# Four layers of a masked spectral convolution on one core: the layer loop of four engines is written out

## The chip, the cores and the metric

The kernel runs on one core of a Trainium2 chip. The metric is the device time of one execution in microseconds, as the median of several runs. The kernel before takes 2604.26 us (three runs, 2601.72 to 2605.37).

## The reference

The input x has shape (8, 8, 11, 384): batch b, node i, channel c, and 384 samples. Each of four layers adds to x a convolution of its group-normed self, with its own complex mask of shape (8, 11, 384, 384) and three vectors of parameters:

```python
def layer(x, knowledge_mask, polarization, gauss_mean, gauss_std):
    v = group_norm(x)
    sig = fft(v)
    mask = softmax(abs(knowledge_mask), axis=-2) * knowledge_mask / abs(knowledge_mask)
    sm = einsum('bics,jcst->bijct', sig, mask)
    tm = einsum('bjct,jcst->bjcs', sig, mask)
    smear = cos(pol) * irfft(sig[:, None] * sm) + sin(pol) * irfft(sig[:, :, None] * tm[:, None])
    mix = exp(-0.5 * ((corr - gauss_mean) / gauss_std) ** 2)
    return x + sum(mix * smear + (1 - mix) * v[:, :, None], axis=2) / N
```

`corr` is the mean over samples of the correlation of two nodes. Layers follow each other: the group norm of a layer needs all channels of the layer before.

## The kernel before, in words

A layer is a head and 88 steps: 11 channels c, in each 8 nodes j. A step handles one mask tile (384x384 complex, 1152 KB), and its parts are spread over five engines that run a few steps apart from each other:

- SP loads the tiles (line 323) and sends a small product z on a round trip through DRAM, once for two steps: `z_rows<-zrow` (line 349) out and `zspread<-z_rows` (line 354) back. SP's program is one straight line before and after.
- ACT squares the tile (line 402), takes a reciprocal magnitude as Ln and Exp (lines 409, 411) and the exponentials (line 417).
- POOL adds squares of real and imaginary part (line 493), makes the weights (lines 499, 501), scales the signal (line 508) and sums the products over j (line 515).
- PE transposes (line 630) and multiplies (lines 670, 694), and in between turns z (line 677).
- DVE makes magnitudes and their maximum (line 888), masks the tile in two orders (lines 900 to 910), copies z out of PSUM (lines 917, 918), and multiplies z by the product of PE (line 932: `acc` at j = 0, `prod` at the others).

Between two layers stands the head: DVE totals the statistics (`gtot`, line 1060), PE and ACT turn them into mean and deviation, and the first signal is transformed. It is a chain through all engines.

Every engine has its own instruction stream, and semaphores tie them together. A semaphore counts up over the whole run, so what a step waits for grows from step to step and from layer to layer. In the kernel before, the 88 steps are written out by Python, but the layers are a loop on each of PE, ACT, POOL and DVE: `with eng.Fori(0, LAYERS) as l`. What is waited for is then an expression of the loop's register, and a register instruction works it out ahead of the wait. Two lines show both kinds of waits of such a place, in `products` of DVE:

```python
eng.wait_ge(sm_psum, past(t + 1))
eng.wait_ge(z_loaded[p % 2], 32 * (it * 2 + p // 2 + 1))
```

Here `t` and `it` hold the register. An instruction of an engine can carry a wait of its own. Further waits stand ahead of it, on instructions that only wait or, in a loop, on register instructions; these the engine's sequencer runs, and it passes on what comes behind them only when their wait is over. At the end of the loop's body a register is counted up and a branch goes back to the body's first instruction.

`Tally` (lines 278 to 292) counts the waits of DVE for itself (`dve_done`), from the loop's register and a constant per layer.

Of the kernel before, what the change touches and what calls it, by code (L numbers as in the profile page):

```python
# [29 lines left out]
B, N, C, S = 8, 8, 11, 384  # L30
LAYERS = 4
# [78 lines left out]
def smear_layers(nc, x, masks, pols, means, stds, const_d, dft_d, idft_d, out):  # L110
    ctx = ExitStack()
    with ctx:
# [164 lines left out]

        class Tally:

            def __init__(self, per_layer):  # L280
                self.per_layer, self.base, self.n = per_layer, 0, 0

            def layer(self, l):
                self.base, self.n = self.n + l * self.per_layer, 0

            def end(self):
                assert self.n == self.per_layer, (self.n, self.per_layer)

            def next(self):

                self.n += 1
                return self.base + (self.n - 1)

        from_one = (x_kept, y_psum, Et_ready, prod_ready, sig_psum, tm_copied, sm_psum, tm_psum, acc_done,
                    xT_psum, mixB_ready, Yt_ready, t1_psum, x_final, z_stored)
# [1 line left out]
        def past(n):  # L297

            return n + 1
# [5 lines left out]
        def prologue(step):  # L305

            for g in range(-AHEAD, 0):
                step(0, g)
# [80 lines left out]
        def _(eng):  # L389
# [46 lines left out]
            def fetch_x(f, at):  # L436

                eng.wait_ge(xT_psum, past(f + 1))
                eng.wait_ge(sig_psum, past(2 * f))
                eng.activation(xT[:, :, :].rearrange("p k r -> p (k r)"), IS[:, at:at + SCH * P], ACT.Copy).then_inc(xT_ready, 1)  # L440

            def fetch_sig(fetch, it, part, at):

                eng.wait_ge(sig_psum, past(2 * fetch + part + 1))
                if part == 0:
                    eng.wait_ge(Yt_ready, past(it))
                m0, n = ((0, 2), (2, 1))[part]
                view = IS[:, at:at + n * 2 * P].rearrange("p (m r h b) -> p m r h b", m=n, r=2, h=2)
                for h, to in enumerate((sigs[0], signext)):
                    eng.activation(to[:, m0:m0 + n, BI:3 * BI].rearrange("p m (r b) -> p m r b", r=2), view[:, :, :, h, :], ACT.Copy)  # L450
                    last = eng.activation(to[:, m0:m0 + n, 0:BI], view[:, :, 1, h, :], ACT.Copy, scale=-1.0)
                    if h == 1:
                        last.then_inc(sig_taken, 1)
                    elif part == 1:
                        last.then_inc(sig_even_ready, 1)

            prologue(step)
            with eng.Fori(0, LAYERS) as l:
                done = l * 4

                eng.wait_ge(mean_psum, l + 1)
                eng.activation(mean[:, :], IS[:, 0:G], ACT.Copy, scale=1.0 / (N * C * GE)).then_inc(mean_ready, 1)
                eng.wait_ge(var_psum, l + 1)
                eng.activation(rstd[:, :], IS[:, G:2 * G], ACT.Ln, bias=gneps[:, 0:1], scale=1.0 / (N * C * GE)).then_inc(act_done, 1)
                eng.wait_ge(act_done, done + 1)
                eng.activation(rstd[:, :], rstd[:, :], ACT.Exp, scale=-0.5).then_inc(rstd_ready, 1)
                fetch_x(l * FETCHES, 512)

                eng.wait_ge(corr_ready, l + 1)
                eng.activation(mixcol[:, :, :], mixcol[:, :, :], ACT.Square).then_inc(act_done, 1)  # L470
                eng.activation(mixrow[:, :, :, :], mixrow[:, :, :, :], ACT.Square).then_inc(act_done, 1)
                eng.wait_ge(act_done, done + 3)
                eng.activation(mixcol[:, :, :], mixcol[:, :, :], ACT.Exp, scale=-0.5).then_inc(act_done, 1)
                eng.activation(mixrow[:, :, :, :], mixrow[:, :, :, :], ACT.Exp, scale=-0.5).then_inc(mix_exp, 1)
                fetch_sig(l * FETCHES, l * C, 0, 0)
                fetch_sig(l * FETCHES, l * C, 1, 512)

                for c in range(C):
                    it, fetches = l * C + c, l * FETCHES + c // 2 + 1
                    for j in range(N):  # L480
                        step(it * N, j, fetches if c % 2 == 1 else None, it,
                             fetches if c % 2 == 0 and c < C - 1 else None)
# [3 lines left out]
        def _(eng):  # L486
# [72 lines left out]
            def signal_taken(it, c, j):  # L559

                if j > 3 or c == 0:
                    return past(it * 2 * TMH)
                return past(it * 2 * TMH - 2)
# [29 lines left out]
                sum_over_j(it * N + N - 1, N - 1, it, c % 2)  # L593

            prologue(step)
            with eng.Fori(0, LAYERS) as l:

                def even_signal(fetches):
                    def scale(t, j, bursts):
                        eng.wait_ge(sig_even_ready, fetches)  # L600
                        scaled_signal(t, j, sigs[0], bursts)
                    return scale

                def odd_signal(copies):
                    def scale(t, j, bursts):
                        eng.wait_ge(sig_odd_ready, copies)
                        scaled_signal(t, j, sigs[1], bursts)
                    return scale

                def no_signal(t, j, bursts):  # L610
                    pass

                for j in range(2):
                    even_signal(l * FETCHES + 1)(l * C * N + j, j, signal_taken(l * C, 0, j))
                for c in range(C):
                    if c == C - 1:
                        following = no_signal
                    elif c % 2 == 0:
                        following = odd_signal(l * (C // 2) + c // 2 + 1)
                    else:  # L620
                        following = even_signal(l * FETCHES + c // 2 + 2)
                    channel(l, c, following)
                finish_sum((l + 1) * C)
# [3 lines left out]
        def _(eng):  # L627
# [161 lines left out]
            eng.wait_ge(params_read, 1)  # L789
            prologue(step)  # L790
            eng.wait_ge(tables_loaded, 2 * 16)
            with eng.Fori(0, LAYERS) as l:
                eng.wait_ge(gtot_ready, l + 1)
                eng.wait_ge(Et_ready, past(l * C * N + 1))
                eng.wait_ge(x_final, past(l * C))
                eng.matmul(IS[:, 0:G], con("samebatch", ALLP), gtot[:, :], start=True, stop=True).then_inc(mean_psum, 1)
                eng.wait_ge(vtot_ready, l + 1)
                eng.matmul(IS[:, G:2 * G], con("samebatch", ALLP), gtot[:, :], start=True, stop=True).then_inc(var_psum, 1)
                fetch_x(l * FETCHES, 512)
                eng.wait_ge(dchot_ready, l + 1)  # L800
                one = dc[:, :, :].rearrange("p h a -> p (h a)")
                eng.matmul(IS[:, 0:CP * N], con("samebatch", ALLP), dchot[:, :, :], start=True, stop=True)
                eng.matmul(IS[:, 96:96 + CP], con("rows2", ALLP), one, start=True, stop=True)
                eng.matmul(IS[:, 128:128 + CP * N], con("batchof", ALLP), dchot[:, :, :], start=True, stop=True)
                for u in range(TMH):
                    last = eng.matmul(IS[:, 224 + u * CP:224 + (u + 1) * CP], con(f"nodeof{u}", ALLP), one, start=True, stop=True)
                last.then_inc(nb_psum, 1)
                eng.wait_ge(nb_copied, l + 1)
                fetch_sig(l * FETCHES, 0, 0)
                fetch_sig(l * FETCHES, 1, 512)  # L810
                eng.wait_ge(sig_taken, 2 * (l * FETCHES + 1))
                turn_z(l * C * N, 0)
                eng.wait_ge(z_copied, l * C * (N // 2) + 1)
                eng.sem_inc(pe_gate, 1)

                for c in range(C):
                    it = l * C + c
                    if c % 2 == 0:
                        eng.wait_ge(sig_even_ready, l * FETCHES + c // 2 + 1)
                    else:  # L820
                        eng.wait_ge(sig_odd_ready, l * (C // 2) + c // 2 + 1)
                    for j in range(N):
                        step(it * N, j, it, c, l * FETCHES + c // 2 + 1 if c % 2 == 1 else None, c == C - 1)
                eng.wait_ge(Et_ready, past((l + 1) * C * N + 1))
                finish_smears((l + 1) * C, 0)
                finish_y((l + 1) * C, 0)
# [1 line left out]

        @block.vector
        def _(eng):  # L830
            chain = Tally(per_layer=14 + (C - 1) * 3 + 5)

            def then(ins):

# [218 lines left out]
            for a in range(0, PAIRS, PIECE):  # L1053
                statistics(ALLP, a, PIECE)
            prologue(step)
            with eng.Fori(0, LAYERS) as l:
                chain.layer(l)


                eng.tensor_reduce(gtot[:, :], gsum[:, :, :].rearrange("p c g -> p g c"),  # L1060
# [70 lines left out]
                eng.wait_ge(x_final, past(it))  # L1131
                eng.sem_inc(dve_gate, 1)
                statistics(LOW, PAIRS - 1)
                chain.end()


_PARAMS = ("knowledge_mask", "polarization", "gauss_mean", "gauss_std")
# [26 lines left out]
```

## Time and profile before

| what | value |
|---|---|
| median of 3 runs | 2604.26 us |
| profiled execution, its own time | 2613.72 us |
| its span | 2611.9 us |
| granted TensorE clock, mean | 0.977 |
| busy: PE, DVE, ACT, POOL | 90%, 82%, 88%, 82% |
| slices (40) that hold the heads of layers 2 to 4 | ACT at 4 tenths, elsewhere mostly 9 |

The profiled execution took 9.46 us more than the median of the runs. Busy shares are means over steps and heads. Register, branch and semaphore instructions do not count as busy; in the chain of waits they appear as an engine's name with a q (DVEq is DVE's sequencer), and "issue" is time for which the profile names no cause.

### The profile page before, as it was taken

What the parts mean: (1) busy time and instruction counts of PE and PEld (TensorE: products, weight loads), DVE (VectorE), ACT (ScalarE), POOL (GpSimd) and SP (SyncE); (2) the same over time, 40 slices, a digit from 0 to 9 for tenths busy, and PEclk for the clock granted to TensorE, in tenths of its full rate; (3) what the DMA queues carried; (4) which work ended last, traced back from release to release, by engine and by line L of the source; (5) the groups of instructions that cost most, each with busy time, mean ns of one, the idle gap of its engine ahead of it and who ended that gap; (6) DMA issues with size and microseconds to landing.
All of it is one profiled execution on the core that took longest, in us unless ns stands there. A gap on an engine that the chain in (4) does not pass through costs nothing.

```text
span 2611.9 us, 71763 instructions
## 1 busy us (share of the span) xinstructions
PE 2356.2 (90%) x24644; PEld 2220.3 (85%) x24644; DVE 2129.5 (82%) x5594; ACT 2288.0 (88%) x3468; POOL 2130.6 (82%) x1939
## 2 busy tenths in 40 slices
PE   3899999999699999999969999999996999999997
PEld 2898998989589989898858888989986888898897
DVE  5788888888578888888858888888886888888887
ACT  5899999999489999999949989999984999899997
POOL 2789889888488898888848888898984888888987
PEclk8999999999799999999989999999997999999999
DMA  5577677766367676766636767776663676676765
GB/s 194 186 225 217 204 221 227 224 210 209 106 210 224 213 219 215 224 212 214 213 107 215 223 195 227 220 225 214 213 211 103 221 227 200 212 224 208 220 215 160
DMA packets 291939, 535.82 MB, mean 205 GB/s; under 512 B 17128, under 2 KB 153704, under 8 KB 291432
## 3 DMA queue, kind: packets, MB, share of 16 engines
q1 hardware_dynamic: 291560, 531.00, 65.1%
q8 instruction: 210, 3.44, 0.5%
q14 instruction: 169, 1.38, 0.2%
HBM read 495.07 MB, written 35.86 MB: 203 GB/s over the span
## 4 chain that ended last, share of the span: by engine, by line
PE 26%; ACT 13%; DMA 11%; DVE 10%; issue 10%; POOL 6%; SPq 2%; DVEq 1%; POOLq 0%; ACTq 0%
PE IS L670 8%; DMA zspread<-z_rows 6%; DMA z_rows<-zrow 5%; ACT squares L402 4%; PE WR L630 4%; ACT wT L409 4%; DVE expT L888 3%; PE QT L630 3%; PE IS L630 3%; ACT expT L417 3%; PE IS L761 3%; POOL wT L499 2%; POOL qsum L493 2%; PE WR L694 2%; PE IS L785 2%
## 5 line engine op out<-in xcount | busy, mean ns | idle before, releaser
L493 POOL TENSOR_TENSOR qsum<-squares 128x1152 f32<-128x1152 f32 x357 | 753.0, 2109 | 99.5 <-ACT squares L402 99.2
L402 ACT ACTIVATE squares<-raw 128x2304 f32<-128x2304 f32 x358 | 755.7, 2111 | 2.4 <-POOL qsum L493 2.4
L417 ACT ACTIVATE expT<-expT,negk 128x384 f32<-128x384 f32 x1065 | 644.3, 609 | 76.2 <-DVE negk L891 74.1
L499 POOL TENSOR_TENSOR wT<-wT,expT 128x768 f32<-128x768 f32 x355 | 650.8, 1833 | 64.0 <-ACT expT L417 61.7
L888 DVE CUSTOM_DVE_ANT_0 expT<-QT,wT 128x384 f32<-128x384 f32 x1065 | 533.4, 550 | 97.1 <-ACT wT L411 75.1
L409 ACT ACTIVATE wT<-QT,tiny 128x1152 f32<-128x1152 f32 x356 | 433.2, 1217 | 80.9 <-PE QT L630 76.2
L670 PE MATMUL IS<-En,sig_even 128*128 128x193 f32 x2304 | 436.4, 340 | 57.2 <-DVE prod L932 39.5
L670 PEld LDWEIGHTS IS<-En,sig_even 128*128 128x128 f32 x2304 | 383.2, 194 | 86.1 <-issue 86.0
L630 PE MATMUL QT<-cst,qsum 128*128 128x128 f32 x3204 | 414.0, 275 | 22.3 <-DVE kmax L888 12.1
L411 ACT ACTIVATE wT<-wT 128x1152 f32<-128x1152 f32 x356 | 415.3, 1167 | 11.3
L630 PEld LDWEIGHTS QT<-cst,qsum 128*128 128x128 f32 x3204 | 362.6, 142 | 30.4 <-issue 24.0
L910 DVE TENSOR_TENSOR Et<-IS,wT 128x579 f32<-128x579 f32 x353 | 268.0, 759 | 121.5 <-PE IS L630 118.2
L670 PE MATMUL IS<-En,sig_odd 128*128 128x193 f32 x1920 | 347.9, 330 | 10.8 <-DVE prod L932 8.7
L630 PE MATMUL IS<-cst,raw 128*128 128x128 f32 x2118 | 304.4, 280 | 38.2 <-DVE zrow L918 37.4
L630 PEld LDWEIGHTS IS<-cst,raw 128*128 128x128 f32 x2118 | 280.9, 210 | 61.6 <-DVE zrow L918 60.9
L670 PEld LDWEIGHTS IS<-En,sig_odd 128*128 128x128 f32 x1920 | 309.4, 189 | 25.8 <-issue 25.7
L630 PE MATMUL WR<-cst,raw 128*128 128x128 f32 x2124 | 310.6, 283 | 0.0
L515 POOL TENSOR_TENSOR acc<-acc,prod 128x386 f32<-128x386 f32 x308 | 292.3, 949 | 3.8 <-DVE prod L932 3.8
L630 PEld LDWEIGHTS WR<-cst,raw 128*128 128x128 f32 x2124 | 281.8, 211 | 0.0
L630 PE MATMUL WR<-cst,wT 128*128 128x128 f32 x2124 | 247.8, 252 | 36.4 <-DVE Et L905 35.2
L900 DVE SCALAR_TENSOR_TENSOR En<-raw,WR 128x579 f32<-128x579 f32 x353 | 267.4, 758 | 6.2 <-issue 1.5
L901 DVE TENSOR_TENSOR En<-raw,WR 128x579 f32<-128x579 f32 x353 | 265.1, 751 | 0.0
(139 smaller groups left out, 3117.8 us busy)
## 6 DMA issues: line engine op xcount, KB each, us to landing
raw<-L_knowledge_mask SPq DMA_DIRECT2D x358, 1152.0 KB, 7.6
zspread<-z_rows SPq DMA_DIRECT2D x352, 193.0 KB, 3.3
z_rows<-zrow SPq DMA_DIRECT2D x352, 96.5 KB, 3.1
dft<-dft_table SPq DMA_DIRECT2D x1, 1152.0 KB, 16.8
xall<-x SPq DMA_DIRECT2D x1, 576.0 KB
out<-xall SPq DMA_DIRECT2D x1, 576.0 KB, 5.0
cst<-consts_table SPq DMA_DIRECT2D x1, 516.0 KB
xall<-x SPq DMA_DIRECT2D x1, 480.0 KB
```

The costliest lines, as they stand in the source:

```text
L402: eng.activation(squares[:, :, :], raw[:, j % RAW, :, :], ACT.Square).then_inc(squares_ready, 1)
L409: eng.activation(w, QT[:, :, 0:S], ACT.Ln, bias=tiny2[:, 0:1]).then_inc(ln_done, 1)
L411: eng.activation(w, w, ACT.Exp, scale=-0.5).then_inc(rinv_ready, 1)
L417: e = eng.activation(a, a, ACT.Exp, bias=negk[:, j % 4, k:k + 1], accum_out=zsum[:, j % 4, k:k + 1])
L493: eng.tensor_tensor(qsum[:, j % 2, :, :], v[:, :, :, 0], v[:, :, :, 1], ALU.add).then_inc(qsum_ready, 1)
L499: eng.tensor_tensor(w[:, 0:2, :], w[:, 0:2, :], e[:, 0:2, :], ALU.mult)
L515: eng.tensor_tensor(a, a, prod[:, :, :], ALU.add).then_inc(acc_done, 1)
L630: return eng.transpose(out, in_, cst[0:k, 0:k])
L670: last = eng.matmul(SM, sigs[par][:, m, (1 - ri) * BI:(3 - ri) * BI], En[:, j % 2, ri, m, :], start=(m == 0 and ri == 0), stop=(m == SCH - ...
L888: eng.tensor_tensor_reduce(expT[:, j % 2, k, :], QT[:, k, 0:S], wT[:, j % 4, k, :], 1.0, 0.0, ALU.mult, ALU.max, kmax[:, j % 4, k:k + 1]). ...
L900: eng.scalar_tensor_tensor(En[:, j % 2, 0, :, :], v[:, :, 0:HALF, 0], TINY, WN, ALU.add, ALU.mult)
L910: eng.tensor_tensor(Et[:, ETSLOT[j % N], 1, :, :], IM, w, ALU.mult).then_inc(Et_ready, 1)
```

## The change

The loops over layers become Python loops, on four engines. The operations, their order on each engine, buffers, semaphores and DMAs stay. What a wait is for becomes a constant, and the register instructions and the branch at the layer's end are no longer there. In `Tally` the count runs through.

```diff
-            def __init__(self, per_layer):
-                self.per_layer, self.base, self.n = per_layer, 0, 0
-
-            def layer(self, l):
-                self.base, self.n = self.n + l * self.per_layer, 0
-
-            def end(self):
-                assert self.n == self.per_layer, (self.n, self.per_layer)
+            def __init__(self):
+                self.n = 0
...
                 self.n += 1
-                return self.base + (self.n - 1)
+                return self.n - 1
...
-            with eng.Fori(0, LAYERS) as l:
+            for l in range(LAYERS):
...
-            chain = Tally(per_layer=14 + (C - 1) * 3 + 5)
+            chain = Tally()
...
-            with eng.Fori(0, LAYERS) as l:
-                chain.layer(l)
+            for l in range(LAYERS):
...
-                chain.end()
```

The line with `Fori` is replaced in the same way on ACT, POOL, PE and DVE. In the changed kernel a line has a number that is six or seven lower (line 932 is 926, line 1060 is 1053).

**DVE, end of a layer.** Before, the body ends with the statistics of the last channel (`m` is their last result), then a register instruction and the branch, which goes back to line 1060; the last row is passed only at the end of the program:

```order
L983 TENSOR_TENSOR scr<-scr 64x384 [waits dve_done]
L837 REGISTER_ALU
L985 TENSOR_REDUCE m<-scr 64x32 [waits dve_done]
L837 REGISTER_ALU
L1056 REGISTER_ALU [waits dve_done]
L1056 COMPARE_AND_BRANCH
L112 UNCONDITIONAL_BRANCH
```

Now, at the end of the first layer:

```order
L977 TENSOR_TENSOR scr<-scr 64x384 [waits dve_done]
L979 TENSOR_REDUCE m<-scr 64x32 [waits dve_done]
L1053 TENSOR_REDUCE gtot<-gsum 128x32 [waits dve_done]
L1056 SCALAR_TENSOR_TENSOR scr<-mean,gsum 128x192 [waits mean_ready]
L1058 SCALAR_TENSOR_TENSOR scr<-scr 128x192 [waits dve_done]
```

The total of the next layer's head follows the last statistic directly.

**DVE, a step with the copy of z and the product.** In these rows instructions that only wait are left out, and their semaphores stand with the next row. Before:

```order
L901 TENSOR_TENSOR En<-raw,WR 128x579
L914 REGISTER_ALU
L915 ISA [waits z_psum]
L917 COPY zrow<-IS 48x128 [waits z_stored]
L918 COPY zrow<-WR 48x65
L905 SCALAR_TENSOR_TENSOR Et<-WR,wT 128x579
L910 TENSOR_TENSOR Et<-IS,wT 128x579 [waits im_ready]
L929 REGISTER_ALU [waits z_loaded0,sm_psum]
L932 SCALAR_TENSOR_TENSOR prod<-IS,mixcol,zspread 128x386 [waits acc_done]
L880 RECIPROCAL zinv<-zsum 128x3 [waits szT_ready,exp_ready]
L884 REGISTER_ALU
```

(ISA at line 915 is two register operations in one instruction.) Now:

```order
L895 TENSOR_TENSOR En<-raw,WR 128x579
L911 COPY zrow<-IS 48x128 [waits z_psum,z_stored]
L912 COPY zrow<-WR 48x65
L899 SCALAR_TENSOR_TENSOR Et<-WR,wT 128x579
L904 TENSOR_TENSOR Et<-IS,wT 128x579 [waits im_ready]
L926 SCALAR_TENSOR_TENSOR prod<-IS,mixcol,zspread 128x386 [waits acc_done,sm_psum,z_loaded0]
L874 RECIPROCAL zinv<-zsum 128x3 [waits szT_ready,exp_ready]
```

The register instructions are gone. In the built program `prod` now has the wait for `acc_done` on one wait-only instruction and those for `sm_psum` and `z_loaded` together on the next; before, the three stood on three instructions, with `z_loaded` first.

In the bodies of the four loops stand 359 register instructions on PE, 406 on DVE, 147 on ACT and 220 on POOL, all of which go. Over the run, with waits and fused register operations, what a sequencer alone handles falls from 3301 to 1718 instructions on PE, from 4187 to 2236 on DVE, from 1066 to 782 on ACT and from 1628 to 1104 on POOL.

## Rows read from the trace of the kernel before

**Rows 1.** The page: busy time, and the chain that ended last by engine.

```profile
PE 2356.2 (90%) x24644; PEld 2220.3 (85%) x24644; DVE 2129.5 (82%) x5594; ACT 2288.0 (88%) x3468; POOL 2130.6 (82%) x1939
...
PE 26%; ACT 13%; DMA 11%; DVE 10%; issue 10%; POOL 6%; SPq 2%; DVEq 1%; POOLq 0%; ACTq 0%
```

**Rows 2.** Who waited for whom: total us, times, longest us.

```profile
ACT wT L409 <- PE QT L630: 76.2, 118, 1.7
DVE prod L932 <- DMA zspread<-z_rows: 66.8, 69, 2.7
DVE acc L932 <- DMA zspread<-z_rows: 47.9, 41, 3.3
PEld IS L796 <- issue: 24.0, 3, 8.2
PE IS L796 <- DVE gtot L1060: 22.6, 3, 7.6
...
DVE gtot L1060 <- issue: 9.1, 3, 3.1
```

**Rows 3.** Chain of waits, from layer 2 to layer 3: start us, us, what.

```profile
1326.74 0.02 issue
1326.77 0.56 DVE m L985
...
1327.42 0.07 DVEq L1056
1327.49 2.74 issue
...
1330.31 0.49 DVE gtot L1060
```

**Rows 4.** Chain of waits, its longest pieces: z's legs through DRAM.

```profile
561.81 5.29 DMA z_rows<-zrow
567.76 3.67 DMA zspread<-z_rows
...
1247.56 3.09 DMA z_rows<-zrow
...
2586.24 3.32 DMA zspread<-z_rows
```

**Rows 5.** Chain of waits: z lands, then a `prod` of line 932 at 668.57 us.

```profile
668.29 0.02 DVEq L924
668.31 0.05 issue
668.36 0.04 DVEq L929
668.40 0.05 issue
668.44 0.02 DVEq L931
668.46 0.10 issue
```

**Rows 6.** Chain of waits: z lands, then an `acc` of line 932 at 717.50 us.

```profile
717.34 0.05 DVEq L931
717.39 0.11 issue
```

**Rows 7.** Chain of waits: ACT's Ln behind PE's transposes, two steps.

```profile
723.33 0.04 ACTq L303
723.36 0.05 issue
723.41 1.23 ACT wT L409
...
1282.33 0.02 issue
1282.35 1.23 ACT wT L409
```

More of the change, by code:

```diff
@@ L791, in _ @@
             eng.wait_ge(tables_loaded, 2 * 16)
-            with eng.Fori(0, LAYERS) as l:
+            for l in range(LAYERS):
                 eng.wait_ge(gtot_ready, l + 1)
@@ L1055, in _ @@
             prologue(step)
-            with eng.Fori(0, LAYERS) as l:
-                chain.layer(l)
+            for l in range(LAYERS):
                 eng.tensor_reduce(gtot[:, :], gsum[:, :, :].rearrange("p c g -> p g c"),
```

## The prediction

> **What bounds the kernel now.** I read the page first, then the list of who waited for whom, then the chain of waits in order of time. The page shows no engine at its limit over the whole span: ACT is busy for 88%, PE for 90% of a modelled time, DVE and POOL for 82% [rows 1]. So the time is made of hand-overs as much as of work. In the chain PE has 26%, ACT 13%, DVE 10%, and DMA 11% [rows 1]. The DMA share is z's round trip through DRAM: the chain passes 38 legs out and 38 legs back, of 3.09 to 5.29 us each, between the first and the last of rows 4. DVE waits at line 932 for z to land: 69 times at `prod` and 41 times at `acc`, 66.8 and 47.9 us in all [rows 2]. The chain isn't followed back beyond its first leg, at 562 us [rows 4], so what I count on it I multiply by 2612/2050 = 1.27 for the whole span.
>
> Two things in the trace belong to the layer loop. At the end of a layer DVE runs its branch (0.07 us) and then stands for 2.74 us, with nothing to wait for, before the next head's `gtot` starts [rows 3]; the list has this as 9.1 us of "issue", 3 times, once per way back [rows 2]. And in front of many waits stands a register instruction. Rows 5 show what that costs when z lands: DVE's sequencer passes line 924, a register instruction of 0.04 us at line 929, and line 931, with 0.05 us behind each of the first two, and 0.28 us go by until `prod` starts. For `acc` z's wait stands on the last instruction, and it takes 0.05 + 0.11 = 0.16 us [rows 6]. So a register instruction on the path costs 0.04 + 0.05 = 0.09 us. Off the path it costs nothing, as the sequencer runs it while the engine works on what it was given before.
>
> **The change part by part.** No operation, transfer or buffer changes, and SP's program is the same; only sequencer instructions go, and some waits change places. The branch and the register instructions go on all four engines, as the order shows, so that the change does nothing at all can be left out.
>
> *The way back.* DVE's 9.1 us become three ordinary gaps, such as the 0.02 us ahead of `m` [rows 3]: 9.0 us less. All of it lies on the path: PE's wait for `gtot` is what ends last at the head's start (22.6 us, 3 times), and the 24.0 us of "issue" of its weight loads there end with the same event [rows 2], so PE's own way back is over by then. ACT and POOL wait behind PE. What is late next is the same chain of the head, 3 us earlier, so nothing takes the gap's place.
>
> *z's landing at `prod`.* The wait for z moves from the first of three sequencer instructions to the last of two, as at `acc`: 0.28 - 0.16 = 0.12 us less [rows 5, 6]. At 69 waits that is 8.3 us at most [rows 2], and nothing at least, if another wait ends just as late. On the chain I expect 38 x 69/110 = 24 of them, x 1.27 = 30; some have one instruction less to lose, so I take 0.10 us each: 3 us.
>
> *The copy of z.* One register operation goes behind the wait for PE's turned z: 0.09 us [rows 5] at up to 38 x 1.27 = 48 copies on the chain, 4.3 us at most. DVE is mostly busy with the masks when z is turned, which covers the sequencer, so I take 1 us.
>
> *Waits of ACT and POOL.* Where a register instruction carried the wait for PE's transposes, Ln starts 0.09 us later than where it carries the wait itself [rows 7]. In the built program 88 of 356 Ln change so: 7.9 us at most. ACT waits there 118 times [rows 2], and a quarter of its Ln lie on the chain, so 2 us. POOL's sums of squares (line 493) have 88 such places and few on the chain: 1 us.
>
> *The heads.* A head is one chain through all engines, and I count about six register instructions on it in the order: 4 heads x 6 x 0.09 = 2 us.
>
> *What is added.* No wait is new, but some go from an instruction onto a wait-only instruction ahead of it, the sequencer then passing on what follows only when it ends. The largest are PE's wait for the copied z (80 of 176 transposes of the imaginary part, with DVE's mask at line 910 behind it), for the copy of tm (92) and for `En` (44). The trace shows no like change; the nearest price is the 0.09 us of above, 216 x 0.09 = 19 us if each were the last to end, and nothing if none is. Most of PE's hand-overs are off the chain, so I take 1 us more.
>
> The sum is 9.0 + 3 + 1 + 2 + 1 + 2 - 1 = 17 us less. Against the profiled execution's own 2613.7 us that is 2596.7 us. That execution stood 9.5 us above the median of the runs, so the forecast is **2587 us**, 0.65% less.
>
> **The rivals.**
>
> *Only the way back counts.* The shorter hand-overs are eaten by what ends next: an engine that gets its input 0.1 us earlier waits 0.1 us longer for another. For it speaks that ACT, at 88% [rows 1], works through many steps without a pause; against it that z's legs, which nothing overlaps, are 11% of the chain. 2604.3 - 9 = 2595 us. The Trainium skill (Runtime: NRT & Kernel Launch, Instruction fetch mechanics) puts the issue floor of a sequencer at about 20 cycles an instruction; at the 0.96 GHz that Advanced Engine Details and Errata (Clock Domains) gives for DVE's sequencer that is an estimate of 0.02 us where the trace shows 0.09 us. By that page of the Trainium skill the hand-overs' five terms, 8 us together, would shrink to 2 us and the time would be 2593 us, close to this rival and counted with it; the rows are of this kernel, and the sum goes by them.
>
> *The sequencers count for more.* DVEq has 1% of the span on the chain [rows 1], 26 us. With the 0.05 us behind each 0.04 us [rows 5] that is 26 x 0.09/0.04 = 59 us; sequencer instructions fall by 43% over the four engines (10182 to 5840), so 25 us, and with the way back 34: 2570 us. For it speaks that a saving falls on parallel paths alike; against it that much of this DVEq time runs beside work of DVE that the chain has cut short.
>
> *The stall stays.* The 2.74 us [rows 3] have no named cause. If DVE had to stand there for its next instructions in straight code too, the 9 us remain, and if the hand-overs are eaten as well, the time is 2603 us. Against it: such stalls stand in DVE's list at the way back only [rows 2], though a layer's body is long straight code already.
>
> *Slower, by z's legs.* The four engines move against the tile loads, and the same leg takes 3.09 or 5.29 us [rows 4] as it meets a load of 1152 KB or not. There are 76 legs on the chain, 97 with the factor. At 17/97 = 0.18 us more a leg the gain is gone; 0.4 us more makes it 97 x 0.4 - 17 = 22 us slower, 2626 us. For it speaks the spread of the legs; against it that SP's order of loads and legs stays, and that an earlier z may as well meet less.
>
> **How the numbers follow.** The forecast has 0.54, only the way back 0.20, the sequencers' larger share 0.16, the stall that stays 0.06, slower legs 0.04. A measurement of this kernel can tell 0.2% from no change, 5.2 us. The first three are faster by more than that: 0.90. Within 0.2% lies the stall that stays, 0.06, and slower are the legs, 0.04. The range goes from the 2570 us of the larger share, with 3 us for the spread of the runs, to 2599 us, the end of what counts as faster: it holds the first three cases with their bounds, and leaves out the last two.
>
> **What would show it.** Right: "issue" ahead of `gtot` (line 1053 now) under 0.3 us in all; from z's landing to `prod` two sequencer pieces at most and about 0.16 us; the idle time of DVE for z at `prod` some 5 us smaller; ACT's Ln always 0.02 us behind PE's transposes; busy times of all engines as before. It would be wrong if a gap of some 3 us stands on DVE at the layer's end, if z's legs have another mean, if PE idles longer behind DVE's copy of z, or if an engine shows pauses of "issue" spread over the steps, which the straight code would then have brought.

## The result

The changed kernel takes **2563.74 us** (median of 4 runs, 2560.47 to 2567.02), the kernel before 2602.99 us beside it: ratio 0.985, 95% interval 0.9829 to 0.9872, so 39 us less. The sign was forecast, the size was not: 17 us were forecast, and 2563.7 us lies below the low end of the range, 2567 us. In two later measurements (e5 and e14 below, each on a chip of its own) the ratio was 0.9845 and 0.9851; their mean with the first, 0.9849, is what the experiments are held against.

The page of the changed kernel, busy time and chain by engine (the profiled execution took 2567.02 us, its span 2565.1 us, mean granted clock 0.984):

```profile
PE 2340.0 (91%) x24644; PEld 2209.1 (86%) x24644; DVE 2126.9 (83%) x5594; ACT 2283.3 (89%) x3468; POOL 2129.3 (83%) x1939
...
PE 50%; ACT 17%; issue 12%; DVE 9%; DMA 6%; POOL 4%; SPq 1%; DVEq 0%; POOLq 0%; ACTq 0%
```

Against [rows 1] the work is the same: DVE, ACT and POOL are busy as long as before, within 5 us, and PE's 16 us less are of a modelled time. So what went is idle time.

TensorE's granted clock has a small part in it at most. Where both kernels ran on one chip, its mean was 0.978 for the kernel before, and 0.981 (e5) and 0.982 (e14) for the changed one. Between executions of one and the same kernel, 0.01 of clock went with some 12 us, so an estimate from these runs is that 3 to 5 of the 39 us go with the clock; which of the two came first isn't shown.

The shares of the two chains can't be set beside each other, as this one is followed back to the span's start and the one of before to 562 us only, but DVEq has gone from 1% to 0%.

Who waited for whom in the changed kernel (total us, times, longest us):

```profile
ACT wT L403 <- PE QT L624: 66.5, 111, 1.6
...
DVE acc L926 <- DMA zspread<-z_rows: 43.1, 41, 4.0
...
DVE prod L926 <- DMA zspread<-z_rows: 30.6, 49, 1.7
...
DVE prod L926 <- issue: 12.9, 9, 3.1
PE IS L790 <- DVE gtot L1053: 12.7, 3, 4.2
```

Read against [rows 2]: the row "`gtot` <- issue: 9.1" has no successor, and PE's wait for `gtot` falls from 22.6 to 12.7 us, 3 times as before: 3.3 us a head. `prod` waits 30.6 us and, under "issue", 12.9 us more. Of these 12.5 us, 8 of the 9 times, are z too: its event falls 0.13 us ahead of the start, but the wait-only instruction that held it began while the work ahead still ran, and the profile doesn't count its wait to `prod`. So it is 43 in place of 66.8 us.

DVE's timeline at the end of layer 3 (start us, us, line, operation) shows the way back gone; `gtot` follows `m` as any instruction follows another, where [rows 3] had 2.74 us:

```profile
1932.92 0.55 DVE L979 TENSOR_REDUCE m<-scr 64x32 f32<-64x384 f32 x1
1933.49 0.47 DVE L1053 TENSOR_REDUCE gtot<-gsum 128x32 f32<-128x192 f32 x1
```

The chain of waits of the changed kernel (start us, us, what), where z lands ahead of a `prod`, where z lands ahead of an `acc`, where PE's transposes end ahead of ACT's Ln, and where ACT's 1/magnitude ends ahead of DVE's product:

```profile
228.60 0.03 DVEq L925
228.64 0.10 issue
228.74 0.63 DVE prod L926
...
1333.38 0.04 DVEq L925
1333.41 0.10 issue
1333.51 0.06 DVE acc L926
...
424.98 0.02 issue
425.01 1.23 ACT wT L403
...
278.38 0.03 issue
278.41 0.05 DVEq L880
278.46 0.13 issue
278.59 0.56 DVE expT L882
```

z to `prod` takes 0.14 us where [rows 5] had 0.28; z to `acc` 0.14 where [rows 6] had 0.16; Ln starts 0.02 us after its event, always, where [rows 7] had both 0.02 and 0.09. The last piece, DVE's product behind ACT's 1/magnitude, still has a sequencer instruction in it, the gate of line 880: 0.21 us in all. It matters for e10.

**A sum over all waits.** From the trace's semaphore events and the starts of the instructions one gets, for each wait that held an engine up, the time from the event to the start. The medians, with the number of such waits in the kernel before:

| place | before, us | after, us | waits | difference, us |
|---|---|---|---|---|
| z to `prod`, two register instructions between | 0.309 | 0.132 | 49 | 8.7 |
| z to `prod`, one between | 0.240 | 0.132 | 19 | 2.1 |
| z to `acc` | 0.181 | 0.132 | 40 | 2.0 |
| PE's turned z to its copy | 0.237 | 0.162 | 13 | 1.0 |
| PE's transposes to ACT's Ln, where a register instruction stood between | 0.102 | 0.023 | 76 | 6.0 |
| PE's signal to ACT's copies | 0.101 | 0.023 | 24 | 1.9 |
| ACT's squares to POOL's sum, where a register instruction stood between | 0.148 | 0.068 | 42 | 3.4 |
| PE's frequent waits (for `prod`, for the mask) | 0.105 | 0.105 | 218 | 0 |

That is 25 us, beside the way back; the prediction had 7 us for these places (z 3, its copy 1, ACT 2, POOL 1). One frequent hand-over went the other way: 44 of PE's transposes that wait for DVE's copy of z start 0.060 us after the event in place of 0.043, as their wait now stands on a wait-only instruction, 0.8 us in all.

### The profile page after: what moved, and what is told of

Its sections match the earlier page's. It is cut to its first block, busy times and chain, and to the rows that moved or that the text cites. A ratio compares the mean times of both kernels' runs of the same rounds, so it can differ in the third digit from the quotient of the medians.

```text
span 2565.1 us, 67417 instructions
## 1 busy us (share of the span) xinstructions
PE 2340.0 (91%) x24644; PEld 2209.1 (86%) x24644; DVE 2126.9 (83%) x5594; ACT 2283.3 (89%) x3468; POOL 2129.3 (83%) x1939
## 4 chain that ended last, share of the span: by engine, by line
PE 50%; ACT 17%; issue 12%; DVE 9%; DMA 6%; POOL 4%; SPq 1%; DVEq 0%; POOLq 0%; ACTq 0%
PE IS L664 16%; PE WR L624 9%; PE QT L624 8%; ACT squares L396 6%; PE IS L624 5%; ACT wT L403 5%; PE WR L688 5%; ACT expT L411 5%; DVE expT L882 4%; DMA z_rows<-zrow 3%; DMA zspread<-z_rows 3%; PE IS L755 2%; PE IS L779 2%; ACT wT L405 2%; POOL wT L493 2%
## 5 line engine op out<-in xcount | busy, mean ns | idle before, releaser
L882 DVE CUSTOM_DVE_ANT_0 expT<-QT,wT 128x384 f32<-128x384 f32 x1065 | 533.7, 551 | 108.6 <-ACT wT L405 83.8
L904 DVE TENSOR_TENSOR Et<-IS,wT 128x579 f32<-128x579 f32 x353 | 268.0, 759 | 123.9 <-PE IS L624 119.6
```

What stands on the lines that cost most here:

```text
L882: eng.tensor_tensor_reduce(expT[:, j % 2, k, :], QT[:, k, 0:S], wT[:, j % 4, k, :], 1.0, 0.0, ALU.mult, ALU.max, kmax[:, j % 4, k:k + 1]). ...
L904: eng.tensor_tensor(Et[:, ETSLOT[j % N], 1, :, :], IM, w, ALU.mult).then_inc(Et_ready, 1)
```

## The experiments

Ratios are to the kernel before, on the same chip, with 95% intervals. "Against the changed kernel" is the ratio less 0.9849, times the median of before in that measurement; with the intervals of both sides it is uncertain by some 7 us, and a smaller difference isn't shown. The changed kernel itself ran beside e6 to e8 and beside e13, e15 and e16, not beside the others. The theory to begin with (A): the 39 us are the way back and late starts behind waits, most of them DVE's waits for z. Its rivals: any register instruction costs alike, wherever it stands (B); the way back is worth more than its 9 us (C).

### The way back or the registers (e1)

The layers are written out on all four engines, but the layer's number is held in a register, so that every wait of before comes back and only the jump is missing. (`Tally` counts on from the first layer, and one semaphore increment more stands at the end of DVE's layer, line 1148.)

```diff
-            for l in range(LAYERS):
+            held = ctx.enter_context(eng.register("layer"))
+            for layer in range(LAYERS):
+                eng.reg_mov(held, layer)
+                l = eng.snap(held, min_val=0, max_val=LAYERS - 1)
```

> The layers are written out on all four engines, but what is waited for is worked out again from a register that is set once per layer: every register instruction of the kernel before is back, the way back is not. Of the 39 us between the kernels (2603 before, 2564 changed), the way back is 9 to 12 us (three heads, each 3 us of DVE and a little more) and the register instructions are the other 27 to 30. Theory A (register instructions at DVE's two hand-overs of z are the bulk): 2592 us, ratio to before 0.996. Rival B (register instructions on all four engines, in proportion to their number): the same 2592 us; this run does not tell A from B, it sizes both. Rival C (the way back is worth most, for instance by more than DVE's gap): 2566 us, ratio 0.986.

Measured: 2600.27 us, ratio 0.9962 (0.9944 to 0.9981), 9.9 us faster than before and 29.5 us slower than the changed kernel. The chain of waits of e1 at a layer's end:

```profile
1959.01 0.02 DVEq L1148
1959.03 0.07 issue
1959.11 0.04 DVEq L1069
1959.14 0.03 issue
1959.17 0.04 DVEq L1070
1959.22 0.05 issue
1959.26 0.49 DVE gtot L1074
```

Two register instructions stand there (lines 1069 and 1070) and cost 0.15 us; the 2.74 us are gone. So the stall is of the jump, not of the registers, and it is worth what the prediction gave it. The other three quarters of the gain are the register instructions. C falls.

### One engine's loop at a time (e2, e3, e4)

The changed kernel, with the loop of before left on DVE alone, on PE alone, or on ACT and POOL:

```diff
-            for l in range(LAYERS):
+            with eng.Fori(0, LAYERS) as l:
```

> Only DVE keeps its loop over layers; ACT, POOL and PE are written out. Theory A: DVE's way back (9) and nearly all of the register instructions that matter (22 to 28) are back, 2595 to 2601 us, ratio to before 0.997 to 0.999. Rival B (in proportion, DVE has 1951 of the 4342 instructions that went): 2564 + 9 + 13 = 2586 us, ratio 0.9935. Rival C: about 2575 us or less.

> Only PE keeps its loop. Its way back lies beside the last statistics of DVE and the wait for gtot, if it takes no longer than those now that DVE comes 3 us earlier. Theory A: 2564 to 2568 us, ratio to before 0.985 to 0.9865. Rival B (1583 of 4342 instructions): 2575 us, ratio 0.989. Rival C (PE's own way back of 3.4 us now ends last in the head): 2564 + 3 x 2 = 2570 us, seen as a gap in the heads alone.

> ACT and POOL keep their loops, DVE and PE are written out. Theory A: ACT's Ln starts 0.08 us later at 88 of 356 places and POOL's sums at 88 more, a part of them on the path: 2566 to 2569 us, ratio to before 0.986 to 0.987. Rival B (808 of 4342 instructions): 2564 + 6 = 2570 us, ratio 0.9875. Rival D (ACT, the busiest engine, counts most): 2575 us or more, ratio 0.989 or more.

Measured: e2 2601.87 us, ratio 0.9958 (0.9939 to 0.9977); e3 2581.9 us, 0.9881 (0.9854 to 0.9907); e4 2581.87 us, 0.9883 (0.9853 to 0.9912). Against the changed kernel that is 28, 8 and 9 us slower. In e2 DVE's `gtot` sits idle again, by the rows of that tile:

```profile
its engine sat idle before it (us, times) until:
  issue: 9.0, 3
```

DVE holds the most, as A has it, but PE, and ACT with POOL, hold more than the prediction's terms for them, though by little more than the uncertainty of each. The three add up to 45 us, the whole to 39: within the uncertainty.

### DVE's registers at z, and everywhere else (e5, e6, e7)

e5 is the changed kernel again. In e6 DVE has registers in `products` and `copy_z` alone, in e7 everywhere but there; no engine has a loop.

```diff
 # e6
-                        copy_z(it * (N // 2) + (j + 1) // 2)
+                        copy_z(itr * (N // 2) + (j + 1) // 2)
...
-                    products(t, c, j, it)
+                    products(itr * N + j, c, j, itr)
```

> The changed kernel itself, as the measure for the three kernels that run beside it. Every theory expects the ratio that it had, 0.985 of the kernel before (0.983 to 0.987). It also tells how far the ratio moves from chip to chip: 0.2% would be the bound below which the differences to the other three mean nothing.

> The changed kernel, but DVE computes the waits of `products` and `copy_z` alone from a register again, as before the change (1104 register instructions; no loop on any engine). Theory A, DVE's hand-overs of z are what the registers cost: 0.18 us at 69 products and 0.05 us at 41 accumulations that wait for z, 0.08 us at some 48 copies, so 12.4 + 2 + 4 = 18 us slower than the changed kernel, 0.7%, and up to 25 us if the other engines follow; `prod` starts 0.3 us after z's landing again where three sequencer instructions stand behind the wait. Rival B, any register instruction costs alike: DVE with all its registers and its way back cost 28 us, some 19 us without the way back; 1104 of 2460 register instructions make 8.5 us, 0.3%. Rival D, a cost at the masks (exp, En, Et) and not at z: under 4 us, 0.15%.

> The other half: DVE computes all waits of its layers from a register, but not those of `products` and `copy_z` (1356 register instructions; no loop on any engine). Theory A: within 5 us of the changed kernel. Rival B: 1356 of 2460 register instructions, 10.5 us slower than the changed kernel, 0.4%. Rival D: 15 to 20 us slower, 0.6 to 0.8%.

Measured: e5 2576.33 us, 0.9845 (0.9824 to 0.9867); e6 2584.04 us, 0.9884 (0.9858 to 0.991); e7 2586.47 us, 0.9888 (0.9865 to 0.9911). The edit of e6 did what it was made for, as its chain of waits shows at a `prod`, 0.24 us from z's landing to the start:

```profile
103.05 4.21 DMA zspread<-z_rows
107.27 0.03 issue
107.30 0.04 DVEq L923
107.33 0.05 issue
107.38 0.02 DVEq L925
107.40 0.10 issue
107.51 0.63 DVE prod L926
```

It cost 9 us, and the rest of DVE's registers 10 us. So by these sizes z is half of DVE's part, not the bulk: A as it stood falls, as the 18 us that it expected of e6 lie outside, and the two shares are near those that B expected (8.5 and 10.5 us).

What e7's registers do away from z shows at `En`, the first mask. The two rows, of the changed kernel and of e7, end with DVE's idle time ahead of it:

```profile
L894 DVE SCALAR_TENSOR_TENSOR En<-raw,WR 128x579 f32<-128x579 f32 x353 | 267.7, 758 | 0.9 <-issue 0.3
...
L902 DVE SCALAR_TENSOR_TENSOR En<-raw,WR 128x579 f32<-128x579 f32 x353 | 267.3, 757 | 5.5 <-issue 0.7
```

The kernel before has 6.2 us there, e6 1.3. Nothing that `En` waits for is late: in e7 153 of the 353 start 0.05 us after DVE's sequencer is done with its last wait, and of these all but one without a semaphore event just ahead. The engine was free and the sequencer was not. At `shared` (line 939) DVE idles some 0.09 us more at 39 of 44 places, too. Together that is 8 us more of idle time in e7; how much of it reaches the end isn't shown.

### Earlier still (e8, e10, e11), and later (e9)

Four kernels change the hand-overs of the changed kernel, without a register. In e8 the wait for z stands first in `products` and `copy_z`, and the gate instruction goes, so that the product or copy carries the wait itself; e10 does that at `magnitudes`; e11 puts the wait that ends last first at two places of PE; e9 puts one sequencer instruction more behind ACT's wait for the transposes.

```diff
 # e8
-                eng.wait_ge(sm_psum, past(t + 1))
                 p = j // 2
                 eng.wait_ge(z_loaded[p % 2], 32 * (it * 2 + p // 2 + 1))
+                eng.wait_ge(sm_psum, past(t + 1))
...
-                eng.sem_inc(dve_gate, 1)
 # e9
                 wait(eng, Et_ready, past(t - 3))
+                eng.sem_inc(act_gate, 1)
                 w = wT[:, j % 4, :, :]
 # e10
                 wait(eng, w_ready, t - 1)
-                eng.sem_inc(dve_gate, 1)
                 for k in range(SCH):
 # e11
-                eng.wait_ge(En_ready, t + 1)
                 eng.wait_ge(prod_ready, past(t))
+                eng.wait_ge(En_ready, t + 1)
```

> The changed kernel, but in `products` and `copy_z` the wait for z stands first and no gate instruction stands between it and the product or the copy, so that the instruction itself carries it (no wait is dropped; 352 + 176 gate instructions fewer, other waits of the same places go ahead of it). In the trace an instruction that carries its wait starts 0.02 us after the event (ACT's Ln), and here some 0.13 us (prod) and 0.16 us (copy) after it. Theory A: 0.11 us at 110 waits and 0.14 us at some 48 copies, 12 + 7 = 19 us at most, and 10 to 19 us faster than the changed kernel (0.4 to 0.7%). Rival B: 352 fewer of some 4300 that the change took out for 29 us, 2 to 3 us, not measurable. Rival E, the z leg has ceased to bind and something else ends the step: no change.

> The changed kernel with one sequencer instruction more (a semaphore increment) between the wait of ACT's Ln and the Ln itself, 356 times; in the trace of the changed kernel 158 Ln wait for PE's transposes, and one such instruction makes the start 0.08 us later (0.10 in place of 0.02 us). Hand-overs count in full (a reading of the first result: all hand-overs that the change shortened add up to some 30 us, and it gained 28 beside the way back): 158 x 0.08 = 12.5 us slower than the changed kernel, ratio 0.990 of before. Hand-overs count in part, as e6 had it (7.7 us of 12.5): 7.5 us, ratio 0.9876. A quarter of them lies on the chain, as the prediction took it: 3 us, not measurable, ratio 0.986.

> The changed kernel, but the gate instruction between the wait for ACT's 1/magnitude and DVE's product with it (`magnitudes`) is gone, so that the product carries that wait itself; 143 of them wait, 0.20 us from event to start, and 0.11 us of it should go (what went at z in e8). In full: 143 x 0.11 = 15.7 us faster than the changed kernel, ratio 0.979. In part as e6: 9 us, ratio 0.981. As e8 had it at z (2.4 us of 13): 3 us, ratio 0.984: then the changed kernel has only little left to gain from hand-overs of DVE, as something beside them ends the steps.

> The changed kernel, with two pairs of PE's waits in the other order: the wait that ends last by the trace (for DVE's product at the smears, 117 times, and for DVE's mask at the transposed weights, 92 times) stands first and is carried by the instruction: 0.04 in place of 0.105 us from event to start. In full: 209 x 0.062 = 13 us faster than the changed kernel, ratio 0.980. In part as e6: 8 us, ratio 0.982. As e8: 2.5 us, ratio 0.984.

| | median, us | ratio | against the changed kernel, us | hand-overs changed, us: waits (in the changed kernel, in the edited one) by medians of the traces |
|---|---|---|---|---|
| e8 | 2573.94 | 0.9829 (0.9805 to 0.9853) | -5 | 104 x -0.108, 13 copies x -0.14: -13 |
| e9 | 2583.39 | 0.9894 (0.9873 to 0.9914) | +12 | 119 to 158 x 0.107: +13 to +17 |
| e10 | 2565.29 | 0.9825 (0.9801 to 0.985) | -6 | 151 to 181 x -0.181: -27 to -33 |
| e11 | 2573.66 | 0.986 (0.9835 to 0.9885) | +3 | 214 x -0.063: -13 |

The chain of waits of e9 at an Ln, 0.13 us after the transposes in place of 0.02:

```profile
158.36 1.00 PE QT L626 x9
159.36 0.02 issue
159.38 0.04 ACTq L403
159.41 0.07 issue
159.49 1.23 ACT wT L405
```

By the medians a later start counted nearly in full here; earlier starts at one place gave a part or nothing, which is clear of the uncertainty for e10 and e11 and hardly for e8. That e8 and e10 gain at all is within it. The expectation of e10 also mis-sized its edit: 0.18 us of each of these hand-overs went, not 0.11.

### Together (e12, e15)

e12 is e8, e10 and e11 in one kernel; e15 is e8 and e10.

> e8, e10 and e11 in one kernel: hand-overs shorter by 13 + 15.7 + 13 = 42 us in all. In full: 42 us faster than the changed kernel, ratio 0.969. If each alone is eaten by a parallel path, but not all together, more than the sum of the three parts, some 25 us, ratio 0.975. As e8: 8 us, ratio 0.982.

> e8 and e10 in one kernel, without e11's order of PE's waits. If PE's order does nothing (e11: no gain), the ratio is e12's, 0.977; if PE's part counts once DVE's hand-overs are short, half of the gain beyond e10 is missing: 0.980. The plain sum of e8's and e10's gains (4 and 6 us) would be 0.981.

Measured: e12 2552.86 us, 0.9774 (0.9748 to 0.98); e15 **2551.47 us**, 0.9762 (0.9741 to 0.9782), beside 2611.64 us before: 23 us faster than the changed kernel, and the fastest kernel of this study. Alone the two parts gave 5 and 6 us; their sum would be a ratio of 0.9805 (itself uncertain by some 0.004), outside the intervals of both kernels that hold the two. So together they gave more than their sum, but with both uncertainties the 12 us of difference are only just shown. PE's order of waits adds nothing. The chain of waits of e15 at the two places, DVE's product behind ACT's 1/magnitude, and `prod` behind z:

```profile
110.58 1.17 ACT wT L405
111.75 0.02 issue
111.77 0.56 DVE expT L881
...
220.79 3.90 DMA zspread<-z_rows
224.69 0.02 issue
224.71 0.63 DVE prod L923
```

And who waited in e15:

```profile
DVE Et L903 <- PE IS L624: 133.3, 223, 2.5
...
DVE expT L881 <- ACT wT L405: 73.1, 182, 2.1
```

DVE waits less at the product, where the changed kernel had 83.8 us, 151 times, and more for PE's transposes (`Et`; 119.6, 125.2 and 119.9 us in the three profiles of the changed kernel): part of what the hand-overs gave up turned into another wait. But e10 alone has 132.0 us there already, so this wait doesn't tell why the two together gave more.

### Late without registers, and PE's registers alone (e13, e14, e16)

e13 is the changed kernel, with constant waits, and with semaphore increments where the register instructions of before stood behind a wait. e14 is the changed kernel again; e16 gives PE its registers (the edit of e1 on PE alone).

```diff
 # e13
-                eng.sem_inc(dve_gate, 1)
+                for _ in range((1, 4, 4, 4, 3, 4, 4, 4)[j]):
+                    eng.sem_inc(dve_gate, 1)
...
+                if t % 8 in (4, 5):
+                    eng.sem_inc(act_gate, 1)
...
+                if t % 8 in (5, 6):
+                    eng.sem_inc(pool_gate, 1)
```

> The changed kernel, with constant waits and no register, but with plain sequencer instructions (semaphore increments) put behind the waits where the kernel before had register instructions there: 2 or 3 more ahead of 7 of 8 products, 1 more ahead of each copy of z, 1 ahead of 88 of 356 Ln and of 88 of 357 sums of squares. Late hand-overs alone (the register instructions cost by their place behind a wait, and nothing else): by the traces of the changed kernel and of before 13.7 us at z, 6 to 8 us at Ln, 3.4 us at the sums, 23 to 25 us slower than the changed kernel, and with a part of it eaten by parallel paths as in e6, 14 to 25 us: ratio 0.990 to 0.994, near e1's 0.996. Something else in the register instructions (their number, their fetching) carries the cost: under 8 us, ratio under 0.988.

> The changed kernel itself again, as the measure beside e13, e15 and e16 on one chip. Every theory: ratio 0.983 to 0.987.

> The changed kernel, but PE computes the waits of its layers from a register (no loop on any engine). In the trace of e3, with PE's loop, the time from event to start was the same as without it at all of PE's frequent waits (0.105 and 0.043 us), and e3's heads were 1.5 us longer. Late hand-overs alone: 0 to 3 us slower than the changed kernel, ratio under 0.986. Register instructions cost by their number: 1436 of some 4500 are PE's, 29 x 0.32 = 9 us, ratio 0.988.

Measured: e13 2585.5 us, 0.99 (0.9879 to 0.992); e14 2573.78 us, 0.9851 (0.983 to 0.9871); e16 2577.3 us, 0.9876 (0.9853 to 0.9898). The chain of waits of e13 ahead of a `prod` with two increments more than in the changed kernel shows what they cost, 0.32 us in all:

```profile
2436.36 0.04 DVEq L932
2436.39 0.07 issue
2436.46 0.02 DVEq L932
2436.48 0.07 issue
2436.55 0.02 DVEq L932
2436.57 0.10 issue
2436.67 0.63 DVE prod L933
```

Summed as in the table of the result, e13 made the hand-overs later by 28 us (now 0.41 us from z to 41 of the `prod`, 0.32 us to 16, 0.13 us to 76 Ln, 0.19 us to 41 sums, 0.26 us to 10 copies), a little more than the registers had, and it cost 13 us, just under the 14 to 25 us of the expectation. So late starts behind waits are a cost of their own, with no register in the program, but they carry some 13 of the 29.5 us, not all. The rest lies in DVE's other registers (e7, 10 us) and PE's (e16, 7 us by the ratio, 3.5 us by the medians of e16 and e14, not clear of zero): 13 + 10 + 7 = 30 us. That this is e1's cost is partly luck, as each term is uncertain by some 7 us. Instruction fetches differ as well (the page has 210 and 169 packets on the two instruction queues before, 199 and 128 in the changed kernel), and no run tells them from the registers.

## Why the prediction was right in sign and wrong in size

Of what was to be seen in the profile, the gap ahead of `gtot`, the 0.14 us and single sequencer piece at `prod`, Ln and the busy times came as forecast; DVE's idle time for z at `prod` fell by some 23 us in place of 5. By the terms of the sum:

- **The way back, 9.0 us: right.** The 2.74 us a layer are gone (timeline above), and e1, which has no jump and all registers, is 9.9 us faster than before (5 to 15 by its interval). The Trainium skill (Runtime: NRT & Kernel Launch, Instruction fetch mechanics) says that a taken branch to a target outside the fetched window makes the sequencer fetch it before it goes on; e1 and e2 agree with it, as the stall comes with the jump and goes with it. The rival in which the stall stays is out.
- **z's landing at `prod`, 3 us, and the copy of z, 1 us: too small.** Two things were off. The price: 0.10 us a wait were taken, where the 49 waits with two register instructions between had 0.18 us to lose, and `acc`, taken at nothing, 0.05 us. And the number: only the 30 landings on the chain were counted. e6 put these registers back for 9 us, uncertain by 7.
- **ACT's Ln, 2 us, and POOL, 1 us: too small, by the weight.** The price of 0.09 us was near (0.08). A quarter of all Ln was the wrong share, as of the 88 that changed 76 waited (table above). What a late Ln costs is less sure: e9 cost 12 us, where its waiting Ln were 13 to 17 us later in all; a quarter of those, 3 to 4 us, is too little, but a quarter of all 356 at 0.107 us, 9.5 us, is not excluded. e4, with both engines' registers and loops, cost 9 us.
- **DVE's other registers: not in the sum,** but for the heads' 2 us. e7 priced them at 10 us. In the traces stand the idle time at `En` and `shared` (8 us, shown at e7), 0.065 us more at 28 of DVE's products behind ACT, 0.012 us more at some 230 other waits, and heads 2.6 us longer in the one profile. How much of each reaches the end isn't settled.
- **Moved waits of PE, 1 us more: about right for the waits, but PE's registers stood at nothing.** The 44 transposes behind the copy of z cost 0.8 us, 0.017 us each in place of 0.09. Against that e16 and e3, with PE's registers, were 7 and 8 us slower, about as much as the uncertainty, though PE's other frequent hand-overs are as late as in the changed kernel. If it is so, the cause stays open.
- **Slower legs: not seen.** z's legs out and back took 3.20 and 3.44 us from issue to landing in the mean before, 3.16 and 3.43 after.
- **The rivals.** The nearest was "the sequencers count for more", 2570 us; it had 25 us for the register instructions, measured 29.5. That is partly luck: its 26 us of DVEq are a rounded 1%, where DVEq's pieces on that chain add up to 15 us. Its argument, that a saving falls on parallel paths alike, has e15 for it, just clear of the uncertainty, and e13 against counting all in full. "Only the way back", 2595 us, is e1's 2600 us beside 2611, and not the changed kernel. The Trainium skill (Runtime: NRT & Kernel Launch, Instruction fetch mechanics) puts a sequencer's issue floor at some 20 cycles an instruction; e6, e9 and e13 show 0.07 to 0.13 us for each one that stands behind a wait, so there the measurement decides.

**The step that failed.** The price of the jump held. What failed is the price of the register instructions, 8 us in the sum and 29.5 in e1, and two steps made it.

The larger is "Off the path it costs nothing, as the sequencer runs it while the engine works on what it was given before". By it DVE's registers away from z had only the heads' 2 us, and PE's nothing, beside the 1 us for moved waits. They cost 10 us (e7) and perhaps 7 (e16), and at `En` the trace shows the sequencer behind the engine. That is up to 16 of the 22 us that are missing.

The smaller: the late hand-overs of z, its copy, ACT and POOL were multiplied by the share of waits that lie on the one chain that the profile follows, 7 us. e13 put them back without a register and lost 13. All of them together add up to 25 us, so the full sum is too much. Which weight is right stays open: e13 lost 13 of 28 us, e9 12 of 13 to 17, e10 gained 6 of some 30, e15 23 of 40 to 46. That an edit which shortens several parallel paths at once gains more than its parts would explain e15 against e8 and e10, but their difference is only just clear of the uncertainty, so this is argued and not shown.

## What to carry to other kernels

Where several engines pass work around a ring with small slack, sum the hand-overs of all paths that an edit shortens as the upper bound: what came out here lay between the chain's share and that sum. Price register instructions away from the waits too, as a sequencer isn't always ahead of its engine: look for small idle times ahead of an instruction that nothing holds up. A register instruction or a gate behind the wait that ends last delayed the start by 0.07 to 0.18 us here: write that wait first, so that the instruction carries it itself, and try the places together, as e15 did. A loop's way back is a small and countable price; the register arithmetic of its waits was three times as much here.

## What the runs showed of the hardware that was not expected

- An instruction that carries its wait starts 0.023 us after the event on DVE and ACT, 0.043 us on PE, 0.068 us on POOL; with one sequencer instruction between, 0.13 to 0.20 us on DVE, 0.13 us on ACT (0.10 where it is a register instruction), 0.060 or 0.105 us on PE, 0.15 to 0.19 us on POOL. The Trainium skill (Perfetto Trace Analysis, Per-engine timelines) has a DVE or ACT instruction decoded and put into a wait queue before its semaphores are met, while a sequencer-only instruction holds the sequencer until its own are; the numbers for DVE and ACT, e8 and e10 above all, agree with it.
- DVE's hand-overs, shortened at z alone, gained 5 us, at the product with 1/magnitude alone 6 us, each uncertain by some 7 us, and 23 us at both.
- A sequencer isn't always ahead of its engine: with register instructions in its stream DVE stood idle for 5.5 to 6.2 us ahead of 353 `En` that nothing held up, with constants 0.9 us.
